# DLRM tower: four one-hot fields of the second block are made during the first, and the first block's order follows the arrival of rows

## The chip, the core and the metric

The kernel runs on one core of a Trainium2 chip: TensorE (PE, with its weight loads, PEld), VectorE (DVE), ScalarE (ACT), GpSimd (POOL), SyncE (SP) and 16 DMA engines. The metric is the device time of one execution in microseconds; lower is better.

## What is computed

For each of 2048 samples, 26 rows of 128 numbers are looked up in 26 tables; with the dense vector that makes 27 vectors. All 351 dot products of pairs of them, and the dense vector, go through three layers.

```python
e = jnp.stack([tbl_0[ids[:, 0]], ..., tbl_25[ids[:, 25]]], axis=1)
T = jnp.concatenate([r_dense[:, None, :], e], axis=1)
Z = jnp.einsum('bnd,bmd->bnm', T, T)          # pairs above the diagonal
h = jnp.concatenate([Z[:, iu0, iu1], r_dense], axis=1)
h = jnp.maximum(h @ W_top1 + b_top1, 0.0)     # 479 -> 512
h = jnp.maximum(h @ W_top2 + b_top2, 0.0)     # 512 -> 256
y = h @ W_top3                                # 256 -> 1
```

## The kernel before

The samples are cut into eight blocks (n) of 256, a block into two tiles (h) of 128. Of the 26 fields, 17 are gathered and nine, from tables of at most 1024 rows, are looked up by products with one-hots.

**Gathers.** POOL issues one indirect DMA for each gathered field of each tile (L356), 34 a block, 272 in all, in the order block, tile, field. It waits for nothing but the ids at the start and, from block 1 on and at each fourth field, until PE has turned the four rows of the block before that the new rows overwrite (L355). PE transposes the rows in groups of four fields (`transposes(n, h, g)`, L371, five groups a tile, the last of one field) into one of two PSUM banks; ScalarE (even turns) or VectorE (odd turns) copies a group into `fieldsT` (`fields_out`).

**One-hots.** `onehots(n, f)` (L381) makes a field of 256 samples with 32 matmuls (L391): eight chunks of 128 table rows, two halves of four chunks, table_hi and table_lo for each. VectorE makes the one-hots ahead of it by comparing broadcast ids with row numbers (`onehot_half`, L649), a unit of two fields at a time, in two halves of four instructions, into a ring of two units. The first two units of each block but block 0 are laid out with gaps (128x513, L664), the others without (128x512, or 128x256 for the last field, L670). The result lies in one of two PSUM banks that all fields and layers take in turn, in the order of the list `USES` (L105); ScalarE copies a field to `fieldsT` (`onehots_out`, L532), for which all Gram products of the block before must have read it.

**Gram.** For each block there are eight tiles of Gram products (`grams`, L405, 16 matmul records a tile), numbers 0 to 3 for the first tile of samples, 4 to 7 for the second, in two PSUM banks: tile m may start when tile m-2 has been copied out by both ScalarE (L562) and VectorE (L723). `gram` holds one half block: tile 4 may be copied into it only when SP's nine moves of the first half (`move_pairs`, L262) have landed. SP moves the products into `pairs`, and ScalarE (`pairs_high`, L548) and VectorE (`pairs_low`, L701) split them for layer 1 (L422 to L424), which PE works on in the block after.

**Order.** Each engine's list is written out by hand. PE in block n > 0: fields 2 to 8 with the groups 2 to 4 of the first tile between them, layer 1 of block n-1, the second tile's groups between Gram tiles 0 to 3, layer 2, tiles 4 and 5, then `EARLY` = 2 groups and `EARLY_ONEHOTS` = 2 fields of the next block, then tiles 6 and 7. In block 0 all nine fields come first, as their tables arrive: each table is loaded by SP, split by ScalarE (`split_high`, L591) and VectorE (`split_low`, L728). The four parts of w1 go the same way: SP loads two of them into `h1` and one into `h2` early, and the last (NO + 3) into `h1` behind the pair moves of the first half (L326); all four are split in block 0. ScalarE makes `pairs_hi` behind the sixth field (L610).

Of the kernel before, what the change touches and what calls it, by code (L numbers as in the profile page):

```python
# [52 lines left out]
def dlrm_tower(nc, dense, ids, ids_t, gather_tables, onehot_tables, w1, b1, w2, b2, w3, out):  # L53
# [44 lines left out]
    EARLY_ONEHOTS = [0] + [2] * (NB - 1)  # L98
# [20 lines left out]
    with ExitStack() as ctx:  # L119
# [3 lines left out]
        def sem(name):  # L123
# [72 lines left out]
        pairs_lo_made = sem("pairs_lo_made")  # L196
        h2_weighted = sem("h2_weighted")
# [13 lines left out]
        w1_places = [h1_flat[:, 0:U1], h1_flat[:, U1:2 * U1],  # L211
                     h2[:, :, :].rearrange("p c b -> p (c b)"), h1_flat[:, 0:U1]]
# [63 lines left out]
        def _(eng):  # L276
# [31 lines left out]
            load_unit(NO + 2)  # L308
# [5 lines left out]
            for n in range(NB - 1):  # L314
                eng.wait_ge(onehot_ready, 2 * (UNITS_BEFORE[n] + APART_UNITS))
                load_ids(n + 1, 0)
                eng.wait_ge(onehot_ready, 2 * UNITS_BEFORE[n + 1])
                load_ids(n + 1, 1)
                if n == 0:
                    eng.wait_ge(lo_made, NO)  # L320
                    load_unit(NO)
                    load_unit(NO + 1)
                move_pairs(eng, n, 0, MOVES, pairs_moved[0])
                if n == 0:
                    eng.wait_ge(lo_made, NO + 1)
# [37 lines left out]
        def _(eng):  # L363
# [44 lines left out]
            def tile_in_fields(n, h):  # L408
# [61 lines left out]
            for n in range(NB):  # L470
                if n == 0:
                    for f in range(NO):
                        onehots(0, f)
                        if f in FIRST_TURNS:
                            transposes(0, 0, FIRST_TURNS[f])
                else:
# [12 lines left out]
                for m in range(max(NH, TG[n] - 1)):  # L489
                    if m < NH:  # L490
                        grams(n, [m])
                    if m < TG[n] - 1:
                        transposes(n, 1, 1 + m)
# [7 lines left out]
                if n < NB - 1:  # L501
# [16 lines left out]
        def _(eng):  # L518
# [8 lines left out]
            def onehots_out(n, f):  # L527
                k = NUMBER["onehot", n, f]
                eng.wait_ge(bank_made, k + 1)
                if f == 0 and n > 0:  # L530
# [3 lines left out]
                               ACT.Copy).then_inc(bank_out, 1)  # L534

# [59 lines left out]
            for n in range(NB):  # L595
                if n == 0:
                    for f in range(NO):
# [19 lines left out]
                for m in range(max(NH, TG[n] - 1)):  # L617
                    if m < NH:
                        gram_out(n, m)
                    if m < TG[n] - 1:  # L620
                        fields_out(n, 1, 1 + m)
# [8 lines left out]
                if n < NB - 1:  # L630
# [17 lines left out]
        def _(eng):  # L648
# [87 lines left out]
            for n in range(NB):  # L736
                if n == 0:
# [12 lines left out]
                    dense_field(0)  # L750
                else:
# [13 lines left out]
                for m in range(max(NH, TG[n] - 1)):  # L765
                    if m < NH:
                        gram_out(n, m)
                    if m < TG[n] - 1:
                        fields_out(n, 1, 1 + m)
                    if not last_block(n) and ahead < 2 * RING:  # L770
                        onehot_half(n + 1, ahead)
                        ahead += 1
                dense_parts(n)
                if n == 0:
                    for f in range(NO, NU):
                        split_low(f)
                if 0 < n < NB - 1:
# [3 lines left out]
                if n < NB - 1:  # L781
# [75 lines left out]
```

## Time and profile before

| | us |
|---|---|
| median of 3 runs | 398.52 (397.36 to 399.92) |
| the profiled execution | 399.12 |
| its span, first to last instruction | 397.3 |
| PE busy in the span | 367.8 (93%) |
| POOL busy | 283.7 (71%) |
| VectorE busy | 234.7 (59%) |
| ScalarE busy | 178.3 (45%) |
| mean granted TensorE clock | 0.983 of full speed |

The page counts an engine as busy while an instruction of its own runs; the span leaves out 1.8 us around it. A granted clock of 1.0 is the upper of TensorE's two levels, 2.4 GHz, and 0.5 the lower, 1.2 GHz. An `idle before` in brackets names what ended the idle time of the engine; "issue" means nothing that the profile shows.

### The profile page before, as it was taken

The numbers are of one execution on the slowest core, as the hardware profiler recorded it, in microseconds if no ns is written. First come the engines' busy times: TensorE is split into PE (matmuls) and PEld (weight loads), VectorE is DVE, ScalarE is ACT, GpSimd is POOL, SyncE is SP. The second block draws the span as 40 slices with busy tenths as digits, with TensorE's granted clock in tenths as the row PEclk, the third lists the DMA queues.
The fourth block names the chain that finished last, engine by engine and source line by source line (L and its number), as shares of the span: only waits on it lengthen the run. The fifth ranks groups of instructions, "written<-read, shape, count | busy, mean of one in ns | idle before, by whom it ended". The sixth has DMA issues, their size and how long they took to land.

```text
span 397.3 us, 7852 instructions
## 1 busy us (share of the span) xinstructions
PE 367.8 (93%) x2976; PEld 353.8 (89%) x2976; DVE 234.7 (59%) x502; ACT 178.3 (45%) x388; POOL 283.7 (71%) x287
## 2 busy tenths in 40 slices
PE   0867897899999999999999999999999999999976
PEld 0867687899999999999999999999999999999965
DVE  4999932786348671878348671868348671832420
ACT  3551434544364363644364363544364363644432
POOL 6787777877777777877777777877777777873320
PEclk9998969999999999999999999999999999999989
DMA  7876223252224423252224323252224323221110
GB/s 264 317 256 226 60 60 103 65 183 54 72 69 115 139 59 83 56 193 55 72 60 123 133 58 83 57 192 54 72 61 125 131 59 82 56 58 35 22 20 1
DMA packets 22530, 39.55 MB, mean 100 GB/s; under 512 B 6954, under 2 KB 14415, under 8 KB 22494
## 3 DMA queue, kind: packets, MB, share of 16 engines
q0 software_dynamic: 9184, 18.00, 17.2%
q1 hardware_dynamic: 13170, 21.00, 16.1%
q8 instruction: 24, 0.39, 0.4%
q14 instruction: 12, 0.10, 0.1%
q10 hardware_dynamic: 140, 0.07, 0.1%
HBM read 35.94 MB, written 0.01 MB: 90 GB/s over the span
## 4 chain that ended last, share of the span: by engine, by line
PE 67%; POOL 15%; issue 7%; ACT 5%; DMA 4%; SPq 1%; DVE 0%; ACTq 0%; POOLq 0%
PE layer L391 26%; PE gram_ps L405 21%; POOL rows L356 15%; PE layer L456 5%; PE turned L378 4%; PE layer L422 3%; PE layer L424 3%; PE layer L423 3%; DMA h<-in_tables 2%; ACT fieldsT L532 2%; ACT gram L562 1%; DMA pairs<-rows 1%; ACT fieldsT L525 1%; PE layer L464 1%; DMA rows<-in_table,gather_ids 1%
## 5 line engine op out<-in xcount | busy, mean ns | idle before, releaser
L356 POOL DMA_INDIRECT rows<-in_table,gather_ids x272 | 277.1, 1019 | 84.1 <-issue 81.7
L391 PE MATMUL layer<-onehot,table_hi 128*128 128x256 f32 x576 | 142.1, 288 | 17.3 <-DVE table_lo L728 9.8
L391 PE MATMUL layer<-onehot,table_lo 128*128 128x256 f32 x576 | 139.8, 284 | 0.0
L391 PEld LDWEIGHTS layer<-onehot,table_hi 128*128 128x128 f32 x576 | 110.4, 192 | 20.2 <-issue 17.8
L405 PE MATMUL gram_ps<-fieldsT 128*122 128x104 f32 x1024 | 120.7, 273 | 1.3 <-issue 1.2
L405 PEld LDWEIGHTS gram_ps<-fieldsT 128*122 128x122 f32 x1024 | 116.7, 191 | 5.3 <-issue 4.4
L391 PEld LDWEIGHTS layer<-onehot,table_lo 128*128 128x128 f32 x576 | 110.5, 192 | 0.0
L562 ACT ACTIVATE gram<-gram_ps 26x208 f32<-26x208 f32 x180 | 60.7, 337 | 62.2 <-PE gram_ps L405 37.9
L670 DVE TENSOR_SCALAR onehot<-ids_all,row_number 128x512 fp32r<-128x512 int32 (+1 forms) x208 | 79.9, 445 | 9.7 <-issue 5.7
L664 DVE TENSOR_SCALAR onehot<-ids_all,row_number 128x513 fp32r<-128x513 int32 x112 | 74.9, 734 | 10.4 <-DMA ids_all<-in_ids_t 10.4
L532 ACT ACTIVATE fieldsT<-layer 128x256 f32<-128x256 f32 x72 | 45.4, 636 | 65.9 <-PE layer L391 58.4
L723 DVE COPY gram<-gram_ps 26x208 f32<-26x208 f32 x60 | 20.5, 357 | 75.0 <-PE gram_ps L405 43.9
L378 PE MATMUL turned<-ident,rows 128*128 128x128 f32 x272 | 42.9, 277 | 5.4 <-DMA rows<-in_table,gather_ids 5.2
L378 PEld LDWEIGHTS turned<-ident,rows 128*128 128x128 f32 x272 | 32.6, 145 | 7.5 <-DMA rows<-in_table,gather_ids 6.8
L680 DVE COPY fieldsT<-turned 128x512 f32<-128x512 f32 (+1 forms) x40 | 25.9, 647 | 19.8 <-PE turned L378 18.8
L456 PE MATMUL layer<-h,w_sb 128*128 128x256 f32 x128 | 28.9, 379 | 0.0
L525 ACT ACTIVATE fieldsT<-turned 128x512 f32<-128x512 f32 (+1 forms) x40 | 27.3, 684 | 3.1 <-PE turned L378 2.3
L456 PEld LDWEIGHTS layer<-h,w_sb 128*128 128x128 f32 x128 | 23.7, 190 | 2.9
L571 ACT ACTIVATE h<-layer,b_sb 128x256 f32<-128x256 f32 x28 | 13.3, 476 | 25.5 <-PE layer L424 25.5
L422 PE MATMUL layer<-pairs_hi,w_hi 126*128 126x256 f32 (+1 forms) x84 | 23.7, 282 | 0.0
L424 PE MATMUL layer<-pairs_hi,w_lo 126*128 126x256 f32 (+1 forms) x84 | 23.7, 282 | 0.0
L423 PE MATMUL layer<-pairs,w_hi 126*128 126x256 f32 (+1 forms) x84 | 23.5, 280 | 0.0
(67 smaller groups left out, 204.9 us busy)
## 6 DMA issues: line engine op xcount, KB each, us to landing
ids_all<-in_ids_t SPq DMA_DIRECT2D x8, 778.5 KB
rows<-in_table,gather_ids POOLq DMA_INDIRECT x272, 2.7
ids_all<-in_ids_t SPq DMA_DIRECT2D x8, 519.0 KB
gram<-in_tables SPq DMA_DIRECT2D x7, 512.0 KB, 5.5
h<-in_tables SPq DMA_DIRECT2D x2, 512.0 KB, 7.4
denseT<-in_dense SPq DMA_DIRECT2D x8, 128.0 KB
h<-in_w SPq DMA_DIRECT2D x4, 256.0 KB, 3.5
pairs<-gram SPq DMA_DIRECT2D x15, 39.0 KB
```

The source lines that it names most:

```text
L356: eng.indirect_dma_start(rows[:, h, f, :], None, gather_tables[f], bass.IndirectOffsetOnAxis(ap=gather_ids[:, n * TB + h, f:f + 1], axis=0))\
L378: mm = eng.transpose(turned_ps[t % 2][:, at:at + P], rows[:, h, f, :], ident[:, :])
L391: mm = eng.matmul(bank(use)[:, 0:BS], part[:, f, half * HC + c, :], onehot[:, u % RING, half * HC + c, f % UNIT * BS:(f % UNIT + 1) * BS], ...
L405: mm = eng.matmul(gram_ps[m % 2][0:GM, g, 0:QUADS * NI], left, right, start=True, stop=True)
L422: eng.matmul(ps, w_hi, hi, start=(first and k == tiles[0]), stop=False)
L423: eng.matmul(ps, w_hi, lo, start=False, stop=False)
L424: mm = eng.matmul(ps, w_lo, hi, start=False, stop=(last and k == tiles[-1]))
L456: mm = eng.matmul(bank(use)[:, 0:BS], w2_sb[:, k, c * P:(c + 1) * P], h1[:, k, :], start=(k == 0), stop=(k == C1 - 1))
L532: eng.activation(fieldsT[:, :, :, NI - f].rearrange("p (h g) q -> p h q g", g=GR), layer_ps[k % 2][:, 0:BS].rearrange("p (h q g) -> p h q ...
L562: eng.activation(to, of, ACT.Copy).then_inc(gram_out_act, 1)
L664: mm = eng.tensor_scalar(onehot[:, u % RING, c, 0:ROWS_OF * row] .rearrange("p (r s) -> p r s", s=row), indices[:, :, 0:row], row_number[: ...
L670: eng.tensor_scalar(onehot[:, u % RING, c, 0:size], ids_all[:, j * PAIR:j * PAIR + size], row_number[:, c:c + 1], None, ALU.is_equal)
```

## The change

Block 1 makes four one-hot fields during block 0 instead of two, and no transposes there. `fieldsT` is still in use by the Gram products of block 0, so ScalarE sets the first two fields aside in `h2` (`set_aside`) and copies them to `fieldsT` after the last Gram tile (`aside_out`, PE waits for both before Gram tile 0 of block 1); the next two stay in the two PSUM banks until then. In block 0, PE's list after the first tile's groups is now: tile 0, group 1, tile 1, field 0, tile 2, field 1, tile 3, group 2, field 2, group 3, field 3, group 4, and tiles 4 to 7 without anything between. VectorE makes two more units (four halves) of one-hots for block 1 in block 0, ahead of copying out tile 4. Only two of the four w1 parts are split in block 0; the other two are loaded by SP behind the first pair moves and split in block 1. In block 1 all five groups of the first tile stand behind fields 4 to 8, one each, and ScalarE makes `pairs_hi` behind all of them. From block 2 on the orders are as before.

```diff
-    EARLY_ONEHOTS = [0] + [2] * (NB - 1)
+    ASIDE = 2
+    EARLY_ONEHOTS = [0, 2 + ASIDE] + [2] * (NB - 2)
...
-        w1_places = [h1_flat[:, 0:U1], h1_flat[:, U1:2 * U1],
-                     h2[:, :, :].rearrange("p c b -> p (c b)"), h1_flat[:, 0:U1]]
+        w1_places = [h1_flat[:, 0:U1], h1_flat[:, U1:2 * U1]] * 2
...
@@ SP
-            load_unit(NO + 2)
...
                 if n == 0:
-                    eng.wait_ge(lo_made, NO + 1)
-                    load_unit(NO + 3)
+                    for f in (NO + 2, NO + 3):
+                        eng.wait_ge(lo_made, f - 1)
+                        load_unit(f)
...
@@ PE, tile_in_fields
+                    if n == 1:
+                        eng.wait_ge(aside_in_fields, ASIDE)
...
@@ PE
+                elif n == 1:
+                    for g in range(TG[1]):
+                        onehots(1, EARLY_ONEHOTS[1] + g)
+                        transposes(1, 0, g)
...
+                if n == 0:
+                    grams(0, [0])
+                    transposes(0, 1, 1)
+                    grams(0, [1])
+                    onehots(1, 0)
+                    grams(0, [2])
+                    onehots(1, 1)
+                    grams(0, [3])
+                    for f in (2, 3):
+                        transposes(0, 1, f)
+                        onehots(1, f)
+                    transposes(0, 1, 4)
...
-                if n < NB - 1:
+                if 0 < n < NB - 1:
                     for g in range(EARLY):
                         transposes(n + 1, 0, g)
                     for f in range(EARLY_ONEHOTS[n + 1]):
...
@@ ScalarE
+            def set_aside(f):
+                k = NUMBER["onehot", 1, f]
+                eng.wait_ge(bank_made, k + 1)
+                eng.activation(h2[:, f, :], layer_ps[k % 2][:, 0:BS], ACT.Copy).then_inc(bank_out, 1)
+
+            def aside_out(f):
+                eng.wait_ge(bank_out, NUMBER["onehot", 1, f] + 1)
+                eng.wait_ge(gram_made, NG)
+                eng.activation(fieldsT[:, :, :, NI - f].rearrange("p (h g) q -> p h q g", g=GR),
+                               h2[:, f, :].rearrange("p (h q g) -> p h q g", q=QUADS, g=GR), ACT.Copy)\
+                   .then_inc(aside_in_fields, 1)
...
+                elif n == 1:
+                    onehots_out(1, ASIDE + 1)
+                    for f in range(ASIDE):
+                        aside_out(f)
+                    for g in range(TG[1]):
+                        onehots_out(1, EARLY_ONEHOTS[1] + g)
+                        fields_out(1, 0, g)
+                        if g == 1:
+                            for f in (NO + 2, NO + 3):
+                                split_high(f)
+                    pairs_high(0)
...
+                    gram_out(0, 0)
+                    fields_out(0, 1, 1)
+                    gram_out(0, 1)
+                    set_aside(0)
+                    gram_out(0, 2)
+                    set_aside(1)
+                    gram_out(0, 3)
+                    for g in range(2, TG[0]):
+                        fields_out(0, 1, g)
+                    for f in (NO, NO + 1):
                         split_high(f)
...
                     if m == NG - 1 and n < NB - 1:
-                        onehots_out(n + 1, 0)
+                        onehots_out(n + 1, 0 if n else ASIDE)
...
@@ VectorE
+                elif n == 1:
+                    dense_field(1)
+                    for g in range(TG[1]):
+                        fields_out(1, 0, g)
+                        if ahead < 2 * UNITS[1]:
+                            onehot_half(1, ahead)
+                            ahead += 1
+                        elif ahead == 2 * UNITS[1]:
+                            for f in (NO + 2, NO + 3):
+                                split_low(f)
+                            ahead += 1
+                    pairs_low(0)
...
+                if n == 0:
+                    gram_out(0, 0)
+                    fields_out(0, 1, 1)
+                    for m in range(1, NH):
+                        gram_out(0, m)
+                        if m < 3:
+                            onehot_half(1, ahead)
+                            ahead += 1
+                    for g in range(2, TG[0]):
+                        fields_out(0, 1, g)
...
                 dense_parts(n)
                 if n == 0:
-                    for f in range(NO, NU):
+                    for f in (NO, NO + 1):
                         split_low(f)
+                    for i in range(2 * RING):
+                        onehot_half(1, ahead)
+                        ahead += 1
```

## Rows read from the trace of the kernel before

**Rows 1.** The page, part 4: the chain that ended last, its shares by engine

```profile
PE 67%; POOL 15%; issue 7%; ACT 5%; DMA 4%; SPq 1%; DVE 0%; ACTq 0%; POOLq 0%
```

**Rows 2.** Windows, blocks 1 and 6: start:end, length, busy by engine, clock, DMA, GB/s

```profile
59.20:103.80 44.60, 41.52 (x341) 39.87 (x340) 27.77 (x60) 20.82 (x46) 34.53 (x34) 1.00 0.34 97
...
282.60:327.20 44.60, 44.54 (x374) 43.20 (x373) 27.75 (x60) 20.89 (x47) 34.23 (x35) 1.00 0.33 93
```

**Rows 3.** The chain in order of time around 115 us: start, length, what

```profile
114.30 2.55 DMA rows<-in_table,gather_ids
116.89 0.33 PE turned L378
```

**Rows 4.** Timeline of PE and weight loads: start, length, what, [idle before]

```profile
115.89 1.34 PE L378 MATMUL turned<-ident,rows 128*128 128x128 f32 x8
...
116.89 0.14 PEld L378 LDWEIGHTS turned<-ident,rows 128*128 128x128 f32 x1 [0.31 <-DMA rows<-in_table,gather_ids]
```

**Rows 5.** POOL's groups, 70.9 to 82.3 us, then 83.9 to 89.2: busy, mean ns, idle

```profile
L356 POOL DMA_INDIRECT rows<-in_table,gather_ids x8 | 9.8, 1225 | 2.4 <-issue 2.4
...
L356 POOL DMA_INDIRECT rows<-in_table,gather_ids x5 | 4.7, 945 | 1.5 <-issue 1.5
```

**Rows 6.** Timeline of VectorE and POOL, 60 to 135 us

```profile
72.81 1.68 DVE L670 TENSOR_SCALAR onehot<-ids_all,row_number 128x512 fp32r<-128x512 int32 x4 [0.19 <-issue]
...
116.62 1.63 DVE L670 TENSOR_SCALAR onehot<-ids_all,row_number 128x512 fp32r<-128x512 int32 x4
...
70.46 2.29 POOL L356 DMA_INDIRECT rows<-in_table,gather_ids  x1 [0.30 <-issue]
...
114.30 0.94 POOL L356 DMA_INDIRECT rows<-in_table,gather_ids  x1 [0.30 <-issue]
```

**Rows 7.** The chain in order of time, late in block 2 and on

```profile
153.54 3.79 PE layer L391 x32
157.33 3.41 PE gram_ps L405 x32
```

**Rows 8.** Timeline of PE, 42 to 60 us

```profile
42.37 0.60 PE L378 MATMUL turned<-ident,rows 128*128 128x128 f32 x4
42.80 1.85 PE L405 MATMUL gram_ps<-fieldsT 128*122 128x104 f32 x16
...
50.05 0.33 PE L378 MATMUL turned<-ident,rows 128*128 128x128 f32 x1 [1.02 <-DMA rows<-in_table,gather_ids]
...
54.04 5.31 PE L405 MATMUL gram_ps<-fieldsT 128*122 128x104 f32 x32 [0.57 <-issue]
```

**Rows 9.** Windows; the third number from the end is the clock

```profile
34.40:36.40 2.00, 0.04 (x1) 0.03 (x1) 1.93 (x3) 0.24 (x1) 1.39 (x3) 1.00 0.80 249
37.10:40.50 3.40, 3.40 (x18) 3.21 (x16) 3.40 (x7) 0.81 (x2) 2.49 (x4) 0.51 0.77 254
47.50:50.00 2.50, 0.66 (x2) 0.28 (x2) 1.84 (x4) 0.62 (x2) 1.89 (x3) 1.00 0.21 52
50.80:57.60 6.80, 6.23 (x31) 5.90 (x30) 3.09 (x7) 2.92 (x7) 5.28 (x6) 0.51 0.22 58
```

**Rows 10.** Timelines of SP, VectorE and ScalarE, 54 to 71 us

```profile
54.38 7.42 SPq L262 DMA_DIRECT2D pairs<-gram  x9
...
65.65 0.69 DVE L728 TENSOR_TENSOR w_lo<-h,w_hi 128x512 fp32r<-128x512 f32 x1 [8.85 <-ACT w_hi L591]
...
70.51 0.63 ACT L532 ACTIVATE fieldsT<-layer 128x256 f32<-128x256 f32 x1 [0.71 <-PE gram_ps L405]
```

**Rows 11.** Timelines of ScalarE, VectorE and PE around the start of layer 1

```profile
80.92 0.94 ACT L548 ACTIVATE pairs_hi<-pairs 126x512 fp32r<-126x512 f32 x2
...
86.15 0.64 ACT L532 ACTIVATE fieldsT<-layer 128x256 f32<-128x256 f32 x1 [1.25 <-PE layer L391]
...
82.22 1.03 DVE L701 TENSOR_TENSOR pairs<-pairs,pairs_hi 126x512 fp32r<-126x512 f32 x2
...
85.95 0.28 PE L422 MATMUL layer<-pairs_hi,w_hi 126*128 126x256 f32 x1
```

**Rows 12.** Instructions by tile, turned: duration ns min/median/max

```profile
L525 ACT ACTIVATE fieldsT<-turned x40: 420/741/753, 15.8 to 367.4; 128x512 f32<-128x512 f32 x32, 128x128 f32<-128x128 f32 x8
```

More of the change, by code:

```diff
@@ L196, in dlrm_tower @@
         pairs_lo_made = sem("pairs_lo_made")
+        aside_in_fields = sem("aside_in_fields")
         h2_weighted = sem("h2_weighted")
@@ L210, in dlrm_tower @@
         h1_flat = h1[:, :, :].rearrange("p c b -> p (c b)")
-        w1_places = [h1_flat[:, 0:U1], h1_flat[:, U1:2 * U1],
-                     h2[:, :, :].rearrange("p c b -> p (c b)"), h1_flat[:, 0:U1]]
+        w1_places = [h1_flat[:, 0:U1], h1_flat[:, U1:2 * U1]] * 2
+        assert ASIDE == C2
         def unit(f):
@@ L488, in _ @@
                 tile_in_fields(n, 0)
[L489 to L493, printed above, removed]
+                if n == 0:
[10 more added lines that the diff above has]
+                    transposes(0, 1, 4)
+                else:
+                    for m in range(max(NH, TG[n] - 1)):
+                        if m < NH:
+                            grams(n, [m])
+                        if m < TG[n] - 1:
+                            transposes(n, 1, 1 + m)
                 if 0 < n < NB - 1:
@@ L529, in onehots_out @@
                 eng.wait_ge(bank_made, k + 1)
-                if f == 0 and n > 0:
+                if f == (ASIDE if n == 1 else 0) and n > 0:
                     eng.wait_ge(gram_made, NG * n)
@@ L616, in _ @@
                 fields_out(n, 1, 0)
[L617 to L621, printed above, removed]
-                if n == 0:
-                    for f in range(NO, NU):
-                        split_high(f)
+                if n == 0:
+                    gram_out(0, 0)
[8 more added lines that the diff above has]
+                    for f in (NO, NO + 1):
+                        split_high(f)
+                else:
+                    for m in range(max(NH, TG[n] - 1)):
+                        if m < NH:
+                            gram_out(n, m)
+                        if m < TG[n] - 1:
+                            fields_out(n, 1, 1 + m)
                 if 0 < n < NB - 1:
@@ L629, in _ @@
                     gram_out(n, m)
-                if n < NB - 1:
+                if 0 < n < NB - 1:
                     for g in range(EARLY):
@@ L764, in _ @@
                 fields_out(n, 1, 0)
[L765 to L772, printed above, removed]
+                if n == 0:
[8 more added lines that the diff above has]
+                        fields_out(0, 1, g)
+                else:
+                    for m in range(max(NH, TG[n] - 1)):
+                        if m < NH:
+                            gram_out(n, m)
+                        if m < TG[n] - 1:
+                            fields_out(n, 1, 1 + m)
+                        if not last_block(n) and ahead < 2 * RING:
+                            onehot_half(n + 1, ahead)
+                            ahead += 1
                 dense_parts(n)
                 if n == 0:
-                    for f in range(NO, NU):
+                    for f in (NO, NO + 1):
                         split_low(f)
+                    for i in range(2 * RING):
+                        onehot_half(1, ahead)
+                        ahead += 1
                 if 0 < n < NB - 1:
@@ L780, in _ @@
                     gram_out(n, m)
-                if n < NB - 1:
+                if 0 < n < NB - 1:
                     for g in range(EARLY):
```

## The prediction

> **What bounds the kernel now.** I read the page first. Its chain that ended last is 67% PE and 15% POOL [rows 1], so two engines share the end, and the question is which of them has it when. The windows by block say that in block 1 (59.2 to 103.8 us) PE has 3.1 us idle, and that a later block takes 44.6 us with PE busy all but 0.1 [rows 2]; six such blocks follow, and the change touches nothing in them.
>
> The chain in order of time shows where POOL hands over. It runs through the gathers, one behind the other, up to the one that starts at 114.30, then through its DMA of 2.55 us, and from 116.89 through PE to the end [rows 3]. That gather is field 15 of the first tile of block 2, the 84th of 272. I call the place where PE needs it **the gate**: the eight transposes of groups 2 and 3 of block 2. PE comes to them at 115.89, and the weight load of field 15 waits 0.31 us [rows 4]. So PE and POOL arrive at the gate almost together, PE 0.3 us early. Behind it PE works at its fixed pace. The end of the kernel is the time at which the gate opens plus a constant, and it opens at the later of two arrivals. This is what I cost.
>
> **POOL's arrival.** A gather waits for nothing that the change moves: 0.30 us of "issue" stand in front of it [rows 6], and the groups that it overwrites were turned a block earlier, also in the new order. It takes 0.95 us, so one starts each 1.25 us; longer ones are what can move. While VectorE compares int32 ids in the 128x512 form (L670), eight gathers have a mean of 1225 ns; under the 128x513 form (L664) five have 945 [rows 5]. That is 8 x 0.28 = 2.2 us a block, 1.34 of it in the one gather of 2.29 us at 70.46 [rows 6]. The change makes the same fields in the same forms, but moves block 1's four long bursts forward to about 59 to 66 us. So the sum for POOL is nothing, with bounds: every one of six bursts at 0.2 us gives 1.0 less, and one more gather like that of 70.46 gives 1.3 more. The Trainium skill (SBUF — State Buffer, "Who interferes with whom") says that a VectorE instruction in a 2-port mode and a GpSimd instruction exclude each other, the later one blocking for the whole of the other. The trace agrees in direction and shows less: by that rule an estimate for four bursts of 1.7 us is 6.8 us of standstill, where eight gathers lost 2.2; as the bursts are as many before and after, POOL's sum is nothing by either.
>
> **PE's arrival, step by step.** Up to 40.6 us the orders are the same.
>
> 1. *40.6 to 60.4.* The new order is six Gram tiles, four one-hot fields and 13 transposes. Two tiles cost 3.41 us and two fields 3.79 [rows 7]: 10.2 + 7.6, 1.4 for transposes (0.43 for four, from their start to that of the tile behind) and 0.6 for the wait ahead of tile 4, as before [rows 8]. Sum 19.8. The rows are there in time: PE waited for field 15 of the second tile until 50.05 [rows 8], and the new order asks for it at 54. The half clock of 50.8 to 57.6 [rows 9] goes too, since the gap in front of it is filled. This is the gain: at 60.4 four fields are done, where the old order had two at 66.7 and two turned groups.
> 2. *60.4 to 66.5.* Tile 6 needs tile 4 out of PSUM on both engines. The old order could do that at 65.65, behind the last w1 part, which SP loads behind nine pair moves of 7.42 us [rows 10]. That part no longer stands there, but in VectorE's new list four halves of one-hots do. VectorE is free of the last turned field at 56.8; dense 0.6; two w1 splits 1.3 (one is 0.69); then four halves, 1.68 each with 0.19 between, 7.3 [rows 6]. That is 66.0, plus 0.4 for the tile. One wait takes the place of the other, and PE is idle for 6.1 us.
> 3. *66.5 to 71.6.* Tiles 6 and 7: 3.41 us at full clock. After 2.0 us without a matmul (34.4 to 36.4) the granted clock was 0.51 for 3.4 us, and after 2.5 us with little work (47.5 to 50.0) for 6.8 [rows 9]. After 6.1 us I expect it surely. It costs half of what is left of it when PE resumes, 0 to 3.4; I take 1.7, from the shorter row.
> 4. *71.6 to 72.4.* The fifth field needs the PSUM bank that ScalarE clears after tile 7: 0.63 for that copy [rows 10] and 0.1 to start. Before, eight transposes covered it.
> 5. *72.4 to 83.7.* Five fields, 9.5, and 17 transposes, 1.8, the last of whose gathers is that of 70.46, in time as now. PE is 2.3 us ahead of 85.95, where layer 1 starts now [rows 11].
> 6. *83.7 to 86.5.* Layer 1 of block 0 needs pairs_lo. ScalarE now makes pairs_hi behind the last field and the last turned group, where it did so at 80.92 between two fields. After the last field: 0.2 to start (86.15 against 85.95), 0.64 the field, 0.42 the turned field, 0.94 pairs_hi, half of 1.03 for the second part of pairs_lo [rows 11, 12]: 2.7, and 0.1 to start. The lead is gone: +0.55 us.
> 7. *Layer 1* follows 2.8 us of idleness, longer than both gaps that brought the half clock [rows 9]. I take one of 3.4 us again, all of it under work: +1.7, bounds 0 and 3.4.
>
> PE comes to the gate at 115.89 + 0.55 + 1.7 = 118.1. Field 15 has been there since 116.85, so the 0.31 us falls away: 1.9 us later than now.
>
> **Edits at no cost.** Two set-asides and their two copies into fieldsT (ScalarE, bounded by 0 and a field's 0.64 each) run beside PE's fields; the first two free the banks some 4 us before they are asked for, the other two delay the fifth field's copy to 76, and its bank is wanted by the seventh at 77. Without that cover each costs 0.6. The last two w1 parts are issued behind the pair moves at 61 and split behind the sixth field near 80, 4 us ahead of layer 1. The second pair moves start at 73.5 and land at 82, under ScalarE's list of step 6. The ids of block 2 follow them on SP at 81 and are there before VectorE is free at 86.5.
>
> **The sum.** The profiled execution took 399.1 us; 1.9 more is 401.0. It lies 0.6 above the median of the three runs, so against the median of 398.5 the forecast is **400.4 us**.
>
> **Rivals.**
> - *The gate stays shut for POOL* (25%). Without the second half clock PE is at the gate at 116.4, without both at 114.7; either way it opens near 116.9, as now: 398.5, within 0.7. For it: PE is only 0.3 us early now, so what PE gains ahead of the gate is lost in a wait for rows. Against it: both gaps are as long as those that halved the clock.
> - *A burst hits the deciding gather* (10%). VectorE starts block 2's 128x512 comparisons at 116.62, 0.73 behind PE at the gate [rows 4, 6]. If PE is early, at 114.7, they start at 115.4, and the deciding gather runs from 114.30 to 115.24. If POOL is over 0.2 us late, it is stretched like that of 70.46, by 1.3; with the delay that led to it 1.6: 400.1.
> - *Faster* (9%). The bursts cost POOL 0.2 each, so that the 84th gather starts 1.0 us earlier, and PE is early too, which needs both clocks full: 397.3 at the least. For more than 1%, 4.0 us, POOL would have to gain more than all bursts of block 1 cost it (2.2); I leave 3% for what I do not see.
> - *Slower by over 1%* (8%). The half clock lasts 6.8 us both times, 1.7 more in step 3 and in step 7: 403.8. It decides from a loss of 4.0 at the gate. For it: the 6.8 us row. Against it: the other row is 3.4, and PE works without a break behind both gaps.
> - *Forecast* (45%): 399.4 to 401.6.
>
> **The numbers.** The cases hold 45, 25, 10, 12 (with the unseen 3) and 8%. The range for 8 in 10 takes the forecast, the shut gate, the hit gather, the small gain, and the lower part of the long half clock: 397.3 to 402.6. One per cent is 4.0 us, about what a measurement of this kernel can tell from no change: faster 3%, same 88%, slower 9%.
>
> **What would show it.** Step 1: no wait for rows between 46 and 57 us, and four fields done at tile 6. Step 2: PE idle from about 60 to 66, ended by VectorE's copy of tile 4. Steps 3 and 7: a granted clock near 0.5 after 66 and after 86. Step 6: about 2.7 us of wait for pairs at layer 1. The gate: field 15 of block 2 waited for or not, and the start of its gather against 114.30. The forecast is wrong if PE is idle for less than 3 us at tile 6, if the half clock stays away at layer 1, or if the 84th gather starts over 1 us from 114.30. Behind the gate blocks of 44.6 us must follow; another pace there would break the argument.

## The result and the profile after

| | before | after |
|---|---|---|
| median of 18 runs each, us | 398.89 (397.10 to 401.14) | 401.69 (400.60 to 402.69) |
| the profiled execution | 399.12 | 400.68 |
| its span | 397.3 | 398.9 |

The ratio of after to before is 1.0072, 95% interval 1.0055 to 1.0088: 2.8 us slower, where 1.9 were forecast. The 18 times of after stand in two clusters, nine from 400.60 to 401.13 and nine from 402.24 to 402.69; the profiled execution is one of the first.

The page of the kernel after, parts 1, 2 and 4:

```profile
PE 367.1 (92%) x2976; PEld 354.9 (89%) x2976; DVE 235.1 (59%) x502; ACT 177.6 (45%) x390; POOL 282.8 (71%) x287
...
PEclk9989996989999999999999999999999999999989
...
PE 85%; ACT 5%; DVE 3%; DMA 2%; issue 2%; SPq 1%; DVEq 1%; ACTq 0%
```

PE is busy for as long as before. The chain is the news: POOL's 15% of [rows 1] are gone from it. What PE waits for says the same, in the list of PE's waits of the kernel after (total us, times, longest):

```profile
PE layer L394 <- DVE table_lo L783: 9.8, 1, 9.8
PE gram_ps L408 <- DVE gram L778: 5.9, 1, 5.9
...
PE layer L427 <- DVE pairs L756: 2.6, 1, 2.6
...
PE layer L394 <- ACT fieldsT L554: 1.8, 2, 1.0
```

No wait for rows is left in the list. The timeline of PE after, at the places of steps 1 to 7:

```profile
38.42 0.71 PE L381 MATMUL turned<-ident,rows 128*128 128x128 f32 x5
39.50 1.95 PE L408 MATMUL gram_ps<-fieldsT 128*122 128x104 f32 x16 [0.38 <-ACT fieldsT L547]
...
56.16 3.63 PE L408 MATMUL gram_ps<-fieldsT 128*122 128x104 f32 x32 [0.52 <-issue]
65.73 5.27 PE L408 MATMUL gram_ps<-fieldsT 128*122 128x104 f32 x32 [5.94 <-DVE gram L778]
71.75 0.39 PE L394 MATMUL layer<-onehot,table_hi 128*128 128x256 f32 x1 [0.75 <-ACT fieldsT L554]
...
85.91 0.36 PE L427 MATMUL layer<-pairs_hi,w_hi 126*128 126x256 f32 x1 [2.57 <-DVE pairs L756]
...
93.20 0.60 PE L381 MATMUL turned<-ident,rows 128*128 128x128 f32 x4
...
117.42 1.04 PE L381 MATMUL turned<-ident,rows 128*128 128x128 f32 x8
```

Tiles 6 and 7 start at 65.73 after 5.94 us of idleness and take 5.27 us where tiles 4 and 5 took 3.63. Layer 1 starts at 85.91 after 2.57 us and lasts 7.29 us, to the transposes at 93.20. The gate is passed at 117.42, eight transposes without a wait. The windows of the kernel after show both half clocks, and an undisturbed block behind the gate:

```profile
62.80:69.40 6.60, 3.67 (x19) 3.71 (x20) 2.75 (x8) 0.08 (x2) 5.08 (x6) 0.52 0.28 81
86.50:89.90 3.40, 3.40 (x19) 3.40 (x19) 3.40 (x6) 0.48 (x1) 2.49 (x4) 0.54 0.34 114
...
59.20:105.20 46.00, 36.74 (x280) 35.83 (x279) 27.39 (x58) 20.10 (x47) 35.33 (x36) 0.89 0.36 100
...
284.00:328.60 44.60, 44.55 (x373) 43.22 (x372) 27.76 (x60) 20.91 (x47) 34.24 (x35) 1.00 0.33 93
```

The block that [rows 2] show with 3.1 us of idleness in 44.6 has 9.3 in 46.0 here. The last row stands as in [rows 2]: nothing moved behind the gate. What PE waited for ahead of tile 6 is VectorE's list, in its timeline after:

```profile
57.77 1.67 DVE L725 TENSOR_SCALAR onehot<-ids_all,row_number 128x512 fp32r<-128x512 int32 x4
59.62 1.68 DVE L725 TENSOR_SCALAR onehot<-ids_all,row_number 128x512 fp32r<-128x512 int32 x4 [0.19 <-issue]
...
63.35 1.68 DVE L725 TENSOR_SCALAR onehot<-ids_all,row_number 128x512 fp32r<-128x512 int32 x4 [0.19 <-issue]
65.22 0.64 DVE L778 COPY gram<-gram_ps 26x208 f32<-26x208 f32 x2 [0.19 <-issue]
```

And POOL, around the first burst and at the 84th gather:

```profile
57.43 1.33 POOL L359 DMA_INDIRECT rows<-in_table,gather_ids  x1 [0.30 <-issue]
59.06 1.18 POOL L359 DMA_INDIRECT rows<-in_table,gather_ids  x1 [0.30 <-issue]
...
113.32 0.95 POOL L359 DMA_INDIRECT rows<-in_table,gather_ids  x1 [0.30 <-issue]
```

Beside the four bursts of VectorE five gathers take 0.2 to 0.4 us more each; none of 2.29 us is there, and the 84th gather starts 1.0 us before that of [rows 3].

### The profile page after: what moved, and what is told of

Its sections match the earlier page's. It is cut to its first block, busy times and chain, and to the rows that moved or that the text cites. A ratio compares the mean times of both kernels' runs of the same rounds, so it can differ in the third digit from the quotient of the medians.

```text
span 398.9 us, 7856 instructions
## 1 busy us (share of the span) xinstructions
PE 367.1 (92%) x2976; PEld 354.9 (89%) x2976; DVE 235.1 (59%) x502; ACT 177.6 (45%) x390; POOL 282.8 (71%) x287
## 4 chain that ended last, share of the span: by engine, by line
PE 85%; ACT 5%; DVE 3%; DMA 2%; issue 2%; SPq 1%; DVEq 1%; ACTq 0%
PE layer L394 34%; PE gram_ps L408 27%; PE layer L461 6%; PE turned L381 6%; PE layer L427 4%; PE layer L429 3%; PE layer L428 3%; ACT fieldsT L554 2%; DMA gram<-in_tables 1%; DVE onehot L725 1%; ACT gram L596 1%; ACT fieldsT L547 1%; DMA pairs<-rows 1%; PE layer L469 1%; DVEq L727 1%
## 5 line engine op out<-in xcount | busy, mean ns | idle before, releaser
L359 POOL DMA_INDIRECT rows<-in_table,gather_ids x272 | 276.2, 1016 | 83.9 <-issue 81.1
L394 PE MATMUL layer<-onehot,table_hi 128*128 128x256 f32 x576 | 144.0, 290 | 16.1 <-DVE table_lo L783 9.8
L408 PE MATMUL gram_ps<-fieldsT 128*122 128x104 f32 x1024 | 119.5, 271 | 7.5 <-DVE gram L778 5.9
L554 ACT ACTIVATE fieldsT<-layer 128x256 f32<-128x256 f32 x70 | 44.0, 636 | 62.0 <-PE layer L394 54.6
L381 PE MATMUL turned<-ident,rows 128*128 128x128 f32 x272 | 40.6, 272 | 0.0
L381 PEld LDWEIGHTS turned<-ident,rows 128*128 128x128 f32 x272 | 31.8, 143 | 0.0
```

What stands on the lines that cost most here:

```text
L359: eng.indirect_dma_start(rows[:, h, f, :], None, gather_tables[f], bass.IndirectOffsetOnAxis(ap=gather_ids[:, n * TB + h, f:f + 1], axis=0))\
L381: mm = eng.transpose(turned_ps[t % 2][:, at:at + P], rows[:, h, f, :], ident[:, :])
L394: mm = eng.matmul(bank(use)[:, 0:BS], part[:, f, half * HC + c, :], onehot[:, u % RING, half * HC + c, f % UNIT * BS:(f % UNIT + 1) * BS], ...
L408: mm = eng.matmul(gram_ps[m % 2][0:GM, g, 0:QUADS * NI], left, right, start=True, stop=True)
L554: eng.activation(fieldsT[:, :, :, NI - f].rearrange("p (h g) q -> p h q g", g=GR), layer_ps[k % 2][:, 0:BS].rearrange("p (h q g) -> p h q ...
```

## The experiments

Every kernel is compared with runs of before on the same chip. "Before" and "after" name the two kernels of the change.

### 1 to 3. Take PE's waits out of the new order

`x1_tiles_first` lets VectorE copy the tiles out between the one-hot halves instead of behind them:

```diff
-                    for i in range(2 * RING):
-                        onehot_half(1, ahead)
-                        ahead += 1
+                    onehot_half(1, 4)
+                    gram_out(0, 4)
+                    gram_out(0, 5)
+                    onehot_half(1, 5)
+                    gram_out(0, 6)
+                    gram_out(0, 7)
+                    onehot_half(1, 6)
+                    onehot_half(1, 7)
+                    ahead += 2 * RING
```

> The changed kernel, with VectorE's four halves of one-hots of block 0 spread behind the copies of tiles 4 to 7 (half 4, tiles 4 and 5, half 5, tiles 6 and 7, halves 6 and 7). Theory (the gap at tile 6 is VectorE's list, and the clock follows the gap): PE starts tile 6 at about 61.5 us instead of 65.7, when the pair moves have landed (ScalarE copies tile 4 at 60.7 in the profile of the changed kernel); the gap falls from 5.9 to under 2 us and no half clock covers tiles 6 and 7, so layer 1 starts about 6 us earlier, near 80, unless the pair moves (7.3 us after tile 7) or the rows of block 1 hold it. At the gate PE is then early and waits for the rows, the 84th gather having started at 113.3: the gate opens at about 116. Span 397.5, 1.4 below the changed kernel, equal to the kernel before. Rival (PE sets the end everywhere, no gate): the whole 6 us come through, span 393. Rival (the gap is made by the pair moves): tile 6 stays at 65, no gain.

`x2_pairs_early` moves ScalarE's `pairs_hi` up by one field:

```diff
                                 split_high(f)
-                    pairs_high(0)
+                        if g == 3:
+                            pairs_high(0)
```

> The changed kernel, with ScalarE's pairs_hi of block 0 behind the fourth of block 1's five turned groups instead of the fifth. Theory (the 2.6 us wait at layer 1 is ScalarE's order): the moves landed by 81.3, so pairs_hi runs at about 81.5 and layer 1 starts within 0.5 us of the last transpose, at 83.5 instead of 85.9, at the full clock (the half clock there cost 1.7 us). PE would be at the gate at 113.4 and waits for the row of the 84th gather, which lands near 115.9: the gate's eight transposes end near 116.1 instead of 118.3. Span 396.9 to 397.5. Rival (the time of the changed kernel comes from another place than the gate): all 4 us come through, 395. Rival (the pairs land later): layer 1 stays at 85.9, 398.9.

`x3_both` has both edits.

> Both edits, tiles first on VectorE and pairs_hi early on ScalarE. PE is then ahead by some 9 us of work at the start of layer 1. Theory (rows set the gate): the same time as with either edit alone, within 1 us, as the gathers come no earlier; PE waits 3 us or more for rows in the second tile of block 1 or at the gate, and a half clock may follow that wait (up to 1.7). Also VectorE starts block 2's comparisons before the 84th gather, which may put it 0.2 to 1.3 later. Span 396.5 to 398.5. Rival (PE sets the end): 389 to 390.

| | median us (range, runs) | ratio to before | span of the profile |
|---|---|---|---|
| `x1_tiles_first` | 399.95 (396.93 to 402.34, 10) | 1.0021 [0.9983, 1.0058] | 395.1 |
| `x2_pairs_early` | 397.71 (396.86 to 399.84, 10) | 0.997 [0.994, 1.0] | 395.2 |
| `x3_both` | 398.71 (397.47 to 402.74, 10) | 1.0004 [0.9964, 1.0044] | 396.9 |

The timelines of PE and the weight loads of `x3_both`:

```profile
61.73 5.31 PE L408 MATMUL gram_ps<-fieldsT 128*122 128x104 f32 x32 [1.98 <-ACT gram L596]
...
115.33 0.14 PEld L381 LDWEIGHTS turned<-ident,rows 128*128 128x128 f32 x1 [0.37 <-DMA rows<-in_table,gather_ids]
116.63 0.14 PEld L381 LDWEIGHTS turned<-ident,rows 128*128 128x128 f32 x1 [1.16 <-DMA rows<-in_table,gather_ids]
```

With the tiles copied first the wait of 5.94 us is one of 1.98, so step 2 named the right cause. But the clock halves behind 1.98 us as well: tiles 6 and 7 take 5.31 us. And PE's lead is worth nothing at the gate, where it now waits for rows again, until 116.63. In `x1_tiles_first` it is the same at 116.31, in spite of 2.48 us for pairs at layer 1. So POOL is the bound again as soon as PE is early, which is the first rival, made true by an edit. The profile of `x3_both` is of an execution at its median; that of `x1_tiles_first` is of the fastest of its ten, 3.0 us under the median, and shows nothing of what the slower ones lose.

`x2_pairs_early` takes the wait ahead of layer 1 away and leaves the one at tile 6, in its timeline of PE:

```profile
66.79 6.05 PE L408 MATMUL gram_ps<-fieldsT 128*122 128x104 f32 x32 [5.93 <-DVE gram L779]
...
85.24 0.36 PE L427 MATMUL layer<-pairs_hi,w_hi 126*128 126x256 f32 x1
...
115.25 1.04 PE L381 MATMUL turned<-ident,rows 128*128 128x128 f32 x8
```

Layer 1 at full clock and without a wait brings the gate to 115.25, ahead of after's 117.42 though tile 6 started 1.1 later. That one line of ScalarE's list is worth 4.0 us of the median of after.

### 4. The same gaps, the clock kept

`x4_clock_kept` is after with transposes of no use in both gaps, 48 behind tile 5 and 22 ahead of layer 1:

```diff
+                if n == 0:
+                    for i in range(48):
+                        eng.transpose(turned_ps[0][:, 0:P], ident[:, :], ident[:, :])
...
+                    for i in range(22):
+                        eng.transpose(turned_ps[1][:, 0:P], ident[:, :], ident[:, :])
```

> The changed kernel with nothing moved; PE gets 48 transposes of the identity (5.1 us) behind tile 5 of block 0 and 22 (2.4 us) ahead of layer 1 in block 1, so that both gaps are filled with work of no use. Theory (the gaps cost by the clock behind them as well as by their length): tiles 6 and 7 take 3.4 to 3.6 us instead of 5.3 and layer 1 5.7 instead of 7.3; both gaps end at the same releaser as before; PE is at the gate 3.3 to 3.5 us earlier than 117.4, so at about 114, and waits there for the row to 115.9. Span 397.2 to 397.6, 1.3 to 1.7 below the changed kernel. Rival (the half clock is not the cause of the slow matmuls, or comes anyway): 398.9 or a little more.

Measured: 398.62 (396.71 to 399.16, 10 runs), ratio 0.9963 [0.993, 0.9995]. Its timeline of PE:

```profile
67.31 3.63 PE L408 MATMUL gram_ps<-fieldsT 128*122 128x104 f32 x32 [0.95 <-DVE gram L784]
...
85.90 0.36 PE L427 MATMUL layer<-pairs_hi,w_hi 126*128 126x256 f32 x1
```

Tiles 6 and 7 start 1.6 us later than in after, but take 3.63 us, so that layer 1 starts at the same 85.9; it takes 5.8 us, and the gate is passed at 115.89. The later start is not the edit's: this execution is 1.3 us behind that of after at Gram tile 0 already (40.84 against 39.50), of which more below. Beside `x12_after_tail`, which is as late there (40.98), it gains 3.3 us up to the gate (115.89 against 119.16), which is what the two half clocks cost `x12_after_tail`, 1.75 and 1.5. The waits of steps 2 and 6 are all there, as time in which PE does nothing of use, and yet the loss is gone. What after loses, it loses by the half clocks behind the waits; for the waits themselves there is time.

### 5 and 6. Whose arrival opens the gate

Both kernels get the same delay on POOL, four memsets one behind the other ahead of block 1's first gather; `x6_after_pool_late` from after, `x7_before_pool_late` from before:

```diff
                         eng.wait_ge(other_ids_loaded, 16)
+                        for i in range(4):
+                            eng.memset(spare[:, :], 0.0).then_inc(spared, 1)
+                            eng.wait_ge(spared, i + 1)
```

> The changed kernel with POOL held up once, ahead of the gathers of block 1, by four dependent memsets of 128x512 (an estimate of 0.5 us each from the ident memset of 0.2 us for 128 columns, 2 us in all, the trace will say). Nothing else moves. Theory (the end is the later of two arrivals at the gate): in the changed kernel PE comes to the gate at 117.4 and the row of the 84th gather lands at 115.9; a delay of d moves the end by d less the 1.5 to 2.2 us of slack (the row is needed some 0.7 after PE begins the gate): 0 to 0.5 us for d = 2. Rival (the gathers do not set anything, or everything): 0, or 2 us. The sister run on the kernel before tells them apart.

> The kernel before with the same delay of POOL ahead of block 1, d about 2 us. Theory: the row of the 84th gather was already waited for by 0.3 us, so the whole delay comes through at the gate: it opens d later, span 397.3 + d, and the weight load of field 15 waits 0.3 + d, unless waits on rows earlier in block 1 (fields 5 to 16 of the first tile, waited for until 74.4) have moved PE as well. Median d above the kernel before, 1.5 to 2.5 us, and the half clock may come after a wait of over 2 us at the gate, 1.7 more. Rival (PE sets the end): no change.

| | median us (range, 4 runs) | ratio to before | 84th gather |
|---|---|---|---|
| `x6_after_pool_late` | 401.16 (400.48 to 402.13) | 1.0088 [1.0057, 1.012] | 116.41 |
| `x7_before_pool_late` | 402.05 (401.87 to 402.3) | 1.0105 [1.0076, 1.0133] | 117.12 |

The delay pushed the start of block 1's gathers by 2.5 us (the gap became 3.74 where it was 1.25), and the 84th by 3.1 and 2.8. Before, all of it comes through: the first matmul behind the gate starts 2.7 us later (119.71 against 116.99), with ten waits for rows, 7.5 us together, and the median is 3.4 higher (402.05 against 398.68), more than the 1.5 to 2.5 that I expected. After, little or nothing does: the ratio is 1.0088 where that of after is 1.0072, 0.6 us more with intervals that overlap, and in the profile the first matmul behind the gate starts 0.7 later (119.03 against 118.35). The weight load that waits at the gate in `x6_after_pool_late`:

```profile
118.93 0.14 PEld L386 LDWEIGHTS turned<-ident,rows 128*128 128x128 f32 x1 [0.65 <-DMA rows<-in_table,gather_ids]
```

Of 3.1 us PE feels 0.65, so POOL's slack in this execution of after was 2.4. The roles are swapped by the change: before, POOL's lateness counts and PE has a little slack; after, PE's counts and POOL has slack.

This profile shows something else as well. PE comes to the gate at 117.59, 0.2 us from after's 117.42, but the half clocks lie otherwise, in its timeline of PE and the window of layer 1:

```profile
65.56 6.78 PE L413 MATMUL gram_ps<-fieldsT 128*122 128x104 f32 x32 [5.95 <-DVE gram L783]
...
87.17 0.36 PE L432 MATMUL layer<-pairs_hi,w_hi 126*128 126x256 f32 x1 [2.48 <-DVE pairs L761]
...
87.20:92.90 5.70, 5.70 (x48) 5.70 (x49) 4.96 (x8) 1.43 (x3) 4.17 (x6) 1.00 0.26 83
```

Behind the same 5.95 us tiles 6 and 7 take 6.78 instead of 5.27, and behind 2.48 us at layer 1 the clock stays full: 5.8 us, where after took 7.29. In `x1_tiles_first` it stays full behind 2.48 us at that place too (83.17 to 88.95). So the second half clock, which I took as certain, comes in some executions and not in others.

### 7 and 8. More slack for POOL

In `x5_both_apart` (`x3_both`) and `x8_apart_tail` (`x2_pairs_early`, with the tail of the next experiment) block 1's one-hots all have the 128x513 form, beside which gathers took 0.945 us [rows 5]:

```diff
-    return n > 0 and j < APART_UNITS
+    return n == 1 or n > 1 and j < APART_UNITS
```

> Tiles first and pairs_hi early, as in x3, and in block 1 all five units of one-hots in the 128x513 layout (L664's form), so that VectorE does no 128x512 comparisons against the gathers before the gate. Theory (POOL's arrival sets the gate, and the 128x512 comparisons cost it): the gathers of block 1 lose 0.3 us or less instead of 2.0 to 2.9, the 84th starts at about 111.5 to 112 instead of 114.0 in x3, and the gate opens 2 us earlier than in x3: span 394.5 to 395.5 with the tail's half clock, 1.7 less without. VectorE's halves take 2.7 instead of 1.9 us; fields 6 to 8 of block 1 may wait up to 1.5 us for them, which the lead covers. Rival (the long gathers come from something else, for instance DMA traffic): the 84th gather starts at 114 as in x3, and the time is x3's.

> A version to beat both: the changed kernel with pairs_hi early, block 1's one-hots in the 128x513 layout, and 16 transposes of the identity (1.7 us of PE work of no use, into a free PSUM bank) in the wait for pairs ahead of the last layer 1. Theory: the tail's half clock (3.4 us long, 1.7 us lost, seen in the profiles of before, after, x3 and x4 and not in x1 and x2, whose part behind the gate is 1.5 us shorter) does not come, so the part from the gate to the end is 278.8 us and not 280.3. The gap at tile 6 grows by VectorE's slower halves (4 us), to about 10 us, so PE comes to the gate at about 119 and not at 115.3 as in x2, and may lose what the tail gives: span 397 to 399. Rival (the halves of the other layout are hidden): PE at the gate at 115, gate open at 114, span 394.

`x5_both_apart`: 400.58 (397.05 to 401.38, 7 runs), ratio 1.0069 [1.0047, 1.0091]. `x8_apart_tail`: 399.21 (398.09 to 400.42, 10), 1.002 [0.9999, 1.0041]. `x5_both_apart` misses what I expected. `x8_apart_tail` was meant to beat both kernels, and does not; its span of 397.4 is within the 397 to 399 that its theory gave. In it the form does free POOL (its 84th gather starts at 111.62), but its comparisons take VectorE longer (0.67 us for one in after's block 2, where the other form takes 0.42), so that tile 6 waits 8.94 us and PE comes to the gate at 117.38. In `x5_both_apart` one gather of 2.14 us stands beside something else, in the timelines of POOL and VectorE:

```profile
77.50 2.14 POOL L359 DMA_INDIRECT rows<-in_table,gather_ids  x1 [0.30 <-issue]
...
77.55 1.27 DVE L784 TENSOR_TENSOR w_lo<-h,w_hi 128x512 fp32r<-128x512 f32 x2
```

Its 84th gather starts at 114.06, not at 111.5. And its median lies 3.6 above its own profiled span and the 1.8 around it; neither this nor the spread of `x1_tiles_first` and `x3_both`, whose times reach 402, is settled.

### 9 to 11. The rest of the loss

Gate to end took 280.3 us before (116.99, the first matmul behind it, to 397.3) and 280.5 after (118.35 to 398.9), but 278.7 in `x1_tiles_first`: there no half clock falls on the last block's layer 1. `x9_before_tail`, `x10_pairs_tail` and `x12_after_tail` are before, `x2_pairs_early` and after with 16 transposes of no use ahead of it:

```diff
             layer3(NB - 2)
+            gram_waits(eng, NB - 1, NG)
+            for i in range(16):
+                eng.transpose(gram_ps[1][:, 0, :], ident[:, :], ident[:, :])
             last_layer1()
```

> The kernel before, with 16 transposes of the identity (1.7 us of PE work of no use) ahead of the last layer 1, in a wait of 1.9 us for pairs. Theory (the part behind the gate comes in two lengths, 278.8 us and 280.4, by whether the half clock falls on the last layer 1): the half clock never comes there, so the executions that had it lose 1.7 us: median 0.5 to 1.7 below the kernel before, 397.2 to 398.4, and a smaller spread. The profile has no window near 0.5 behind 380 us. Rival (the spread comes from the gathers): the median stays within 0.3 of the kernel before.

> The changed kernel with pairs_hi early (x2) and the filled wait ahead of the last layer 1 (x9). Theory: the gate opens as in x2, 0.5 to 0.8 us before that of the kernel before, and the tail has the full clock: 396.0 to 397.2, faster than both kernels by 0.5% or a little more against before. Rival: as x2, 397.7.

> The changed kernel with the filled wait ahead of the last layer 1 alone. In the two profiles the gate ends 1.5 us later after the change, but the medians are 2.8 apart. Theory (the rest is the tail's half clock, which the changed kernel meets more often): with the tail filled in both, the distance to the filled kernel before (397.35) falls to 1.5 to 2.0: 398.9 to 399.4. Rival (the rest lies ahead of the gate, as a longer half clock behind the gap at tile 6 in every second execution, which would also make the changed kernel's two clusters of times, near 400.9 and 402.5): the two clusters stay, each 1.7 lower: near 399.2 and 400.8, median between them.

| | median us (range, runs) | ratio to before |
|---|---|---|
| `x9_before_tail` | 397.35 (396.98 to 398.44, 11) | 0.9949 [0.993, 0.9967] |
| `x10_pairs_tail` | 396.91 (396.70 to 397.69, 10) | 0.9946 [0.9921, 0.997] |
| `x12_after_tail` | 400.70 (399.33 to 401.77, 12) | 1.002 [1.0003, 1.0038] |

The filled tail is worth 0.5% to before and to after alike: 1.0020 / 0.9949 = 1.0071, the 1.0072 of the unfilled pair. My theory that the part of the loss I had not forecast lay in the tail falls. The rival to it expected the two clusters again, near 399.2 and 400.8: of the twelve times three lie from 399.33 to 399.80 and nine from 400.54 to 401.77. `x10_pairs_tail` is the fastest of all, 0.5% under before; but `x9_before_tail` has all of that from the tail alone (0.9949 against 0.9946), so even with `pairs_high` early the new order brings nothing that these runs could tell.

Where the rest lies shows in the timeline of PE of `x12_after_tail`, beside the rows of after above:

```profile
39.84 0.84 PE L381 MATMUL turned<-ident,rows 128*128 128x128 f32 x5
40.98 1.95 PE L408 MATMUL gram_ps<-fieldsT 128*122 128x104 f32 x16 [0.29 <-ACT fieldsT L550]
...
67.20 5.38 PE L408 MATMUL gram_ps<-fieldsT 128*122 128x104 f32 x32 [5.94 <-DVE gram L781]
...
87.58 0.36 PE L427 MATMUL layer<-pairs_hi,w_hi 126*128 126x256 f32 x1 [2.57 <-DVE pairs L759]
...
119.16 1.03 PE L381 MATMUL turned<-ident,rows 128*128 128x128 f32 x8
```

The same waits of 5.94 and 2.57 us, but everything 1.5 later from Gram tile 0 on (40.98 against 39.50), and 1.7 at the gate (119.16 against 117.42). The first two rows are of code that the change does not touch. What differs is where an early half clock falls: in the windows, ahead of that tile in `x12_after_tail`,

```profile
37.00:40.40 3.40, 3.40 (x19) 3.40 (x18) 3.40 (x6) 0.32 (x1) 2.48 (x4) 0.54 0.76 252
```

and 12 us before it in after, ahead of the 2 us in which PE is idle in either kernel (34.4 to 36.4, [rows 9]) and which can take it up:

```profile
25.10:28.50 3.40, 3.40 (x19) 3.40 (x19) 3.21 (x8) 1.23 (x2) 2.79 (x3) 0.55 0.98 309
```

Of the 14 profiles of this case seven have Gram tile 0 at 39.3 to 39.7 us and seven at 40.1 to 41.1, whichever kernel it is. All seven of the late kind have a half clock near 37 us (`x2_pairs_early` one near 25 as well); of the early kind six have one near 25, and `x8_apart_tail` has neither. The kernel before does not care: `x9_before_tail` is of the late kind and `x11_before_w1_late` (below) of the early one. Timeline of PE of `x9_before_tail`:

```profile
41.13 1.95 PE L405 MATMUL gram_ps<-fieldsT 128*122 128x104 f32 x16 [0.38 <-ACT fieldsT L528]
...
45.48 1.85 PE L405 MATMUL gram_ps<-fieldsT 128*122 128x104 f32 x16
...
115.55 1.04 PE L378 MATMUL turned<-ident,rows 128*128 128x128 f32 x8
```

Timeline of PE of `x11_before_w1_late`:

```profile
39.66 1.95 PE L405 MATMUL gram_ps<-fieldsT 128*122 128x104 f32 x16 [0.38 <-ACT fieldsT L525]
...
45.26 0.33 PE L378 MATMUL turned<-ident,rows 128*128 128x128 f32 x1 [0.91 <-DMA rows<-in_table,gather_ids]
45.42 1.86 PE L405 MATMUL gram_ps<-fieldsT 128*122 128x104 f32 x16
...
115.59 1.04 PE L378 MATMUL turned<-ident,rows 128*128 128x128 f32 x8
```

1.47 us apart at tile 0, 0.06 at tile 2, and at the gate 0.04: before the change the early one waits for a row until 45.26, the late one has no wait there, and the difference is gone. After the change no row is waited for on the way and it arrives whole. That this also makes the two clusters of after's times, some 1.5 us apart, fits, but rests on two profiles. Against the other cause that I had set down, a longer half clock behind the gap at tile 6, speaks that 16 of the 18 executions of after, eight in each cluster, have the same mean granted clock, 0.979, where 3.4 us more at half clock would lower it by 0.004 (an estimate, half of 3.4 in 398.9), and that in `x6_after_pool_late`, which has such a half clock (and none at layer 1), PE is not later at the gate.

### 12. One part alone

`x11_before_w1_late` is before with the last w1 part split between fields of block 1:

```diff
-                    for f in range(NO, NU):
+                    for f in range(NO, NU - 1):
...
+                        if n == 1 and k == 4:
+                            split_high(NU - 1)
```

(and `split_low` likewise on VectorE.)

> The kernel before with one part of the change alone: the last w1 part, whose split held ScalarE from copying tile 4 until 65.65, is split in block 1, by ScalarE and VectorE behind the fifth field. Theory (in the kernel before nobody waits for that copy, as PE makes two fields until 66.7, and the gate is the gathers'): nothing, 398.9 within 0.5; tile 6 still starts at 66.8, tile 4 is copied at about 63.3. The gap of VectorE's list at 54.9 gets shorter. Rival (the w1 part holds PE): tile 6 earlier by 2 us and 2 us less.

Measured: 399.21 (397.56 to 400.67, 10 runs), ratio 1.0 [0.9976, 1.0024]. Moving the w1 part neither costs nor brings anything by itself, since the way to the gate has slack in the old order.

## Why the prediction was right, and where its size was off

The direction, the class (within 1%), the mechanism and the range (397.3 to 402.6 us) held; the loss is 2.8 us, not 1.9.

- **Step 1** (four fields done by 60.4, no wait for rows): PE was through with tile 5 at 59.8, and waited for no row.
- **Step 2** (6.1 us for VectorE's list, tile 6 at 66.5): 5.94 us, 65.73 in the one profile and 67.20 in the other. `x1_tiles_first` shows that the list was the cause: with the copies ahead of the halves 1.96 us are left.
- **Steps 3 and 7** (a half clock behind each gap, 1.7 us each): tiles 6 and 7 took 1.64 longer (5.27 against 3.63), and layer 1 1.5 (7.29 against the 5.8 of `x4_clock_kept`). The first half clock lasted 6.6 us, but half of it passed while PE stood idle, so its price was the shorter one's. `x4_clock_kept` shows that these two are the loss. That both must come was too sure: behind a gap of 2.48 us at layer 1 the clock stayed full in `x6_after_pool_late` and `x1_tiles_first`, and the first cost 1.6 to 3.2 us behind the same 5.9 us of idleness, in different executions.
- **Steps 4, 5 and 6**: 0.75 for 0.73; the fields and transposes in 11.6 us (71.75 to 83.34) for 11.3; 2.57 for 2.7. `x2_pairs_early` confirms the cause.
- **The gate at 118.1**: 117.42 and 119.16, the forecast between the two kinds of execution.
- **POOL's arrival**: forecast at nothing, with a bound of 1.0 earlier. The 84th gather came at 113.32, on that bound, because the bursts cost it the small price only. Since PE is the later one, that gained nothing.
- **Behind the gate** the blocks kept their 44.6 to 44.7 us.
- A count to set right: a one-hot field is 16 matmuls (two halves of four chunks, high and low), not 32; the 32 of 3.79 us in [rows 7] are two fields, as the sum has them.

The term that was mis-sized is the base of the sum, in two ways. "Up to 40.6 us the orders are the same" is true, and I took from it that what happens there is the same for both. It is, but its effect is not: a PE that is 1.5 us late at 40 us is forgiven in the old order and not in the new. A single profile of before could not show the second kind of execution. And the gate of before opens earlier than the profiled execution had it: 116.99 there, with its 84th gather at 114.30, but 116.5 in `x9_before_tail` and `x11_before_w1_late`, with theirs at 112.82 and 113.50. The "0.31 us falls away" of the sum gave a gain that the usual execution of before has already. Taken together, as an estimate from these five profiles: before opens at 116.5, after at 118.35 or 120.09, in the middle 119.2; that is 2.7, and the medians have 2.8.

The first rival (POOL keeps the gate shut) has a mechanism that is real and a condition that was not met, an early PE. `x1_tiles_first` and `x3_both` made it so by their shorter gap at tile 6, and both then wait at the gate, until 116.3 and 116.6.

The new order does fill PE's waits between 46 and 57 us, but the lead is lost at once in the stop for VectorE behind tile 5, and had it been kept, it would have become a wait for rows at the gate.

## What to carry to other kernels

Where two streams meet, cost a reordering at the meeting point and ask who is last there in each kind of execution: a loss on the stream that is early is free, and an order that removes its small waits also removes what forgives earlier losses. An idle gap of the matmul engine can cost twice, by its length and by a half clock behind it, and the second part can cost where the first is free; where a gap can't be closed, matmuls of no use in it may win that part back. When an instruction moves down a list, look up what now stands directly ahead of the next copy out of PSUM: here one call, `pairs_high` a field too late, was worth 4 us.

## What the runs showed of the hardware

- The granted clock halved behind a gap of 1.96 us (`x1_tiles_first`) as it did behind 5.94; each time work of 3.6 us took 5.3 to 6.8. The length of the gap alone does not decide: behind 2.57 us at layer 1 it halved (after), behind 2.48 us at the same place it did not (`x6_after_pool_late`, `x1_tiles_first`).
- Here gathers beside bursts of four comparisons, 1.68 us in all, mostly took 0.2 to 0.4 us longer, no more than one comparison of 0.42. The Trainium skill (SBUF — State Buffer, "Who interferes with whom") has a VectorE instruction in a 2-port mode and a GpSimd instruction exclude each other, for the whole of the one that came first; that is said of one instruction, and the prediction's 6.8 us took four of them for one. The few gathers of over 2 us beside bursts (2.29 in before, 2.08 in `x1_tiles_first`) lost more than one comparison, and no run shows why.
- A gather of 2.14 us stood beside two `w_lo` subtractions (`x5_both_apart`), and one of 1.46 beside three of them in before (54.95), where I had reckoned with the comparisons alone.
- Filling the last gap narrowed the times: 396.98 to 398.44 in `x9_before_tail`, where before has 397.10 to 401.14.
